# Loading most spectral weights from GpSimd's DMA queue instead of SyncE's

**Profiler page.** One profiled execution on the slowest core, in us unless ns is written; L12 is line 12 of the kernel. 1 busy time (PEld: TensorE's weight loads), 2 busy tenths in 40 slices (PEclk: granted clock), 3 DMA queues, 4 the chain that ended last, 5 costly groups with the idle time before them and its releaser, 6 DMA issues.

```text
span 1522.5 us, 22985 instructions
## 1 busy us (share of the span) xinstructions
PE 1148.3 (75%) x7926; PEld 634.0 (42%) x7926; DVE 806.1 (53%) x1231; ACT 753.2 (49%) x1003; POOL 170.9 (11%) x160
## 2 busy tenths in 40 slices
PE   8998665577947369767466976645979996889996
PEld 3444352254435136436224634522643322473364
DVE  2014496257659427658644864951774542642255
ACT  2221584466768347767544776843778212013221
POOL 1000011112001102101110110110132000000021
PEclk8788887789888779798777978877989997855698
DMA  2104468530337851054874023794000000000000
GB/s 64 28 1 140 89 183 236 127 130 1 73 83 234 215 130 60 16 104 141 230 168 139 1 51 69 225 229 107 4 28 0 0 3 2 0 1 0 0 11 21
DMA packets 86307, 127.31 MB, mean 84 GB/s; under 512 B 46792, under 2 KB 46792, under 8 KB 86024
## 3 DMA queue, kind: packets, MB, share of 16 engines
q1 hardware_dynamic: 77344, 108.62, 26.6%
q10 hardware_dynamic: 8704, 16.78, 5.1%
q0 software_dynamic: 128, 0.27, 0.0%
HBM read 82.38 MB, written 9.57 MB: 60 GB/s over the span
## 4 chain that ended last, share of the span: by engine, by line
PE 36%; issue 21%; DMA 17%; DVE 15%; ACT 4%; POOL 3%; SPq 2%; DVEq 1%; POOLq 0%; ACTq 0%
DMA abuf<-stage 7%; DMA zdram<-stage 5%; DVE big L573 4%; DMA big<-zdram 4%; PE bank L1357 3%; PE bank L1363 3%; DVE eb L549 3%; PE bank L1256 3%; PE bank L1084 2%; PE bank L1022 2%; PE bank L1097 2%; PE bank L1011 2%; PE bank L1348 2%; PE bank L1040 2%; PE bank L1300 2%
## 5 line engine op out<-in xcount | busy, mean ns | idle before, releaser
L1167 PE MATMUL bank<-cst,abuf 128*128 128x256 f32 x512 | 139.9, 403 | 35.3 <-DMA abuf<-stage 35.3
L1120 PE MATMUL bank<-big,cst 128*128 128x512 f32 x96 | 75.5, 923 | 117.0 <-DMA big<-zdram 115.3
L589 DVE BATCH_NORM_STATS2 stats<-hbuf 128x6 f32<-128x512 f32 x128 | 85.6, 689 | 143.8 <-ACT hbuf L917 140.5
L1167 PEld LDWEIGHTS bank<-cst,abuf 128*128 128x128 f32 x512 | 104.0, 204 | 105.0 <-issue 53.6
L1108 PE MATMUL bank<-cst,abuf 128*128 128x128 f32 x512 | 86.6, 329 | 75.4 <-DMA abuf<-stage 39.6
L1125 PE MATMUL bank<-hbuf,lcst 128*128 128x512 f32 x256 | 130.4, 599 | 0.0
L892 ACT ACTIVATE big<-bank 64x256 f32<-64x256 f32 x128 | 81.3, 635 | 72.4 <-PE bank L1108 71.3
L1108 PEld LDWEIGHTS bank<-cst,abuf 128*128 128x128 f32 x512 | 75.9, 231 | 95.1 <-DMA abuf<-stage 43.1
L573 DVE COPY big<-bank 64x256 f32<-64x256 f32 x128 | 79.4, 620 | 57.9 <-PE bank L1108 56.6
L909 ACT ACTIVATE stage<-bank 128x512 f32<-128x512 f32 x64 | 37.2, 594 | 146.6 <-PE bank L1120 111.8
L537 DVE TENSOR_SCALAR rb<-xd,tv 128x512 f32<-128x512 f32 x128 | 99.5, 818 | 14.9 <-DVE xd L531 11.5
(11 more groups left out here) (260 smaller groups left out, 1912.3 us busy)
## 6 DMA issues: line engine op xcount, KB each, us to landing
big<-wspec SPq DMA_DIRECT2D x128, 512.0 KB, 5.4
abuf<-stage SPq DMA_DIRECT2D x64, 256.0 KB
abuf<-stage ACTq DMA_DIRECT2D x64, 256.0 KB
zdram<-stage SPq DMA_DIRECT2D x256, 32.0 KB, 3.5
big<-zdram SPq DMA_DIRECT2D x48, 128.0 KB, 9.4
abuf<-toks SPq DMA_DIRECT2D x8, 256.0 KB, 3.8
posb<-pos SPq DMA_DIRECT2D x8, 256.0 KB, 11.2
stage<-zdram SPq DMA_DIRECT2D x16, 128.0 KB, 2.9
```

The source lines that it names most:

```text
L589: V.bn_stats(stats[:, q, :], hbuf[:, q % BP, 512 * (q // BP):512 * (q // BP + 1)]).then_inc(o_stats, 1)
L1167: ins = mm(banks[OB[q % NO]][:, 256 * h:256 * (h + 1)], abuf[:, 2 * xg + h, P * bp:P * (bp + 1)], c("idft_y"), start=False, stop=(h == 1))
```

**Starting point.**

| | before |
|---|---|
| time, median of 3 runs | 1527.17 us (1526.38 to 1530.32) |
| span of the profiled execution | 1522.5 us |
| PE busy | 1148.3 us (75%) |
| DVE busy | 806.1 us (53%) |
| ACT busy | 753.2 us (49%) |
| POOL busy | 170.9 us (11%) |
| queue q1 (SP's) | 108.62 MB, 26.6% of 16 engines' span |
| queue q0 (software, GpSimd's) | 0.27 MB, 0.0% |

**Task.**

```python
def _spectral_conv(h, w1, w2):
    xf = jnp.fft.rfft2(h)
    top = jnp.einsum('bixy,ioxy->boxy', xf[:, :, :M1, :M2], w1)
    bot = jnp.einsum('bixy,ioxy->boxy', xf[:, :, -M1:, :M2], w2)
    ...
    return jnp.fft.irfft2(of, s=(h.shape[-2], h.shape[-1]))
...
for l in range(LAYERS):
    sc = _spectral_conv(h, w1r[l] + 1j * w1i[l], w2r[l] + 1j * w2i[l])
    pw = jnp.einsum('bihw,oi->bohw', h, pw_w[l]) + pw_b[l][None, :, None, None]
    y = sc + pw
    ...
    h = jax.nn.gelu(y, approximate=False)
```

**Modification.** The first eight tiles of a layer stay with SP. The other 24 are issued by GpSimd, two behind the mix of each of the first 12 `ky`, on semaphores of their own (`w_more`). GpSimd's sums of the text units now stand between these loads at fixed places: one before the first step, one behind every second step, the rest after the last. TensorE waits for `w_in` or `w_more`, by the number of the tile.

```diff
-        w_in = [sem(f"w_in{i}") for i in range(NW)]
+        w_in = [sem(f"w_in{i}") for i in range(NW)]; w_more = [sem(f"w_more{i}") for i in range(NW)]
...
                     for ky in READ_Z[step]:
                         z_read(ky)
-                    for n in range(2 * step + NW, min(2 * step + NW + 2, 2 * KY)):
-                        weights(n)
...
-                for m in range(UNITS):
-                    if m == 4:
-
+                def weights(n):
+
+                    used = pool.snap(32 * l + n + 1)
+                    pool.wait_ge(mix_mm, used)
+                    pool.dma_start(wring[:, n % NW, :], wspec[bass.ds(2 * KY * l + n, 1)].rearrange("l p n -> (l p) n")
+                                   ).then_inc(w_more[n % NW], 16)
+
+                unit_sum(0)
+                for ky in range(KY):
+                    for n in range(2 * ky + NW, min(2 * ky + NW + 2, 2 * KY)):
+                        weights(n)
+                    if ky == 4:
                         pool.wait_ge(h_ready, 16 * l + 16)
                         pool.dma_start(lcst[:, :], lconst[bass.ds(l, 1)].rearrange("l p n -> (l p) n")).then_inc(lc_in, 16)
+                    if ky % 2 == 1:
+                        unit_sum(1 + ky // 2)
+                for m in range(1 + KY // 2, UNITS):
                     unit_sum(m)
...
-                            pe.wait_ge(w_in[n % NW], 16 * (2 * KY // NW * l + n // NW + 1))
+                            if n < NW:
+                                pe.wait_ge(w_in[n], 16 * (l + 1))
+                            else:
+                                pe.wait_ge(w_more[n % NW], 16 * ((2 * KY // NW - 1) * l + n // NW))
```

**Forecast.** It took the 16 shared DMA engines, 78% busy, and the DRAM round trip to bound the mix stage's second half. A gain of 6.5 us a layer, 26 us in four, gave 1527 - 26 = 1501 us, range 1465 to 1542.

**After the run.** The edit hardly moved the run time (+0.36%).

The changed kernel took 1531.27 us (median of 20 runs, 1525.89 to 1537.58); the kernel before, in runs beside it, 1525.32 us (20 runs). The ratio is 1.0036, with a 95% interval of 1.0022 to 1.0050: slower by some 6 us. The profiled execution of the changed kernel spans 1532.1 us.

What follows compares the result with a forecast made beforehand.

Steps and rivals of the forecast that it cites:

- The chain of the second half of the mix runs through the round trip by DRAM: Mix stage, second half: a store took 7.15 us to land, two reads of it 10.36 and 10.92 us.
- The prediction's sum: Mix stage: store and two reads falling to their medians, 3.7 + 7.5 + 8.0, about 19 us a layer.
- The late reads are slow because they stand in one queue behind weights: Mix stage, second half: late reads queue behind 512 KB weight tiles; the median for early reads is 2.9 us.
- a third of the possible gain: Mix stage: of about 19 us a layer, 6.5 us taken as gained, 26 us in four layers.
- this competition: Mix stage: GpSimd issues the new tile just ahead of that mix's store, so they compete; gain cut to a third.
- Stores gain as well: Mix stage, second half: a store off the weights' queue falls from 7.15 us to the 3.5 us median at best.
- In the first half nothing can be gained: Mix stage, first half: VectorE carries the chain, so no gain there.
- GpSimd's issues and late sums are off the path: GpSimd, 11% busy: 24 issues of 0.56 us, nothing on the path apart from some late sums.
- the 13 us a layer of the prediction: GpSimd: cost of 24 issues of 0.56 us each in a layer.
- The other side: Software queue slower or holding back stores, TensorE waiting for weights: 5 us more a layer, 1547 us; chance of slower 0.27.
- some 5 us: Mix stage: TensorE's wait for weights, against 21.7 us for the late stores and reads.

**Why the prediction was wrong.**

The measured 1531 us lies within the stated range of 1465 to 1542 us, but the forecast was 1501 us, a gain of 26 us, and the kernel lost 6. The main cause is that the last eight weight tiles of a layer, on a queue of their own, overtook the reads that TensorE was waiting for: the first late read of a layer took 18.5 to 19.3 us and not 10.4 to 13.2. With these eight tiles alone on GpSimd's queue the kernel took 1533.1 us against 1527.5 before (1.0038, 1.0021 to 1.0056), the whole loss; with the other 16 alone 1527.5 us (1.0006, 0.9986 to 1.0026); with all 24 there, but the last six issued only when the reads had landed, 1520.6 us (0.9948, 0.9926 to 0.9970).

Point by point:

- *The chain of the second half of the mix runs through the round trip by DRAM.* Right for the reads. The sum over the four layers of TensorE's wait for the first late read goes with the time, apart from differences that lie within the noise:

| kernel | wait for the first late read, four layers | time |
|---|---|---|
| last six tiles held back | 7.2 + 7.6 + 7.8 + 6.5 = 29.2 us | 1520.6 us |
| new order of sums, all tiles on SP | 49.7 us | 1527.2 us |
| first 16 tiles on GpSimd | 51.7 us | 1527.5 us |
| before | 13.4 + 12.5 + 14.4 + 13.4 = 53.7 us | 1525.3 and 1527.5 us |
| the change | 16.8 + 17.6 + 17.6 + 17.1 = 69.2 us | 1531.3 us |
| last eight tiles on GpSimd | 67.2 us | 1533.1 us |

TensorE's wait for all late reads together went from 115.3 us before to 123.8 us in the change, and to 90.0 us with the last six tiles held back. The prediction's sum also gave 3.7 us of a layer to a store ahead of the read. That term has no place there: the read of frequencies 4 and 5 waits for the stores of these frequencies, and not for the store of frequency 8 that the chain shows in front of it.

- *The late reads are slow because they stand in one queue behind weights; off that queue they share the engines packet by packet with them, and a third of the possible gain comes of it.* This is the step that failed, and in sign. That weights slow the read is right: with none beside it, it took 4.4 to 6.5 us. But they were for the most part not ahead of it. The packets of weights (128 to a tile) that moved between the issue of the read of frequency 5 and its landing, by layer:

| kernel | packets of weights | of tiles issued after the read | the read took |
|---|---|---|---|
| last six tiles held back | 0 | 0 | 4.4 to 6.5 us |
| before | 317 to 435 | 249 to 326 | 10.4 to 13.2 us |
| the change | 550 to 596 | 512 | 18.5 to 19.3 us |
| last eight tiles on GpSimd | 685 to 741 | 384 to 512 | 18.6 to 20.0 us |

Before, only 45 to 115 of them were of tiles issued ahead of the read; with the change it is 38 to 84, so there was little to gain from leaving the queue. What one queue did was to keep later tiles back, though not wholly: no tile issued after the read landed before it, and 249 to 326 of their 512 packets had moved. On two queues all 512 had, those of four tiles. The prediction named this competition and priced it as a smaller gain; it was a loss of 5.7 to 8.4 us in this read. Why one queue holds later tiles back only in part stays open.

- *Stores gain as well.* Not shown. VectorE's wait for them fell from 82.7 to 67.3 us in the program, but its wait for TensorE at the same copy rose from 20.3 to 40.0 us, and both together rose; in the mix stage of the second layer its wait for stores rose too, from 17.5 to 19.5 us. What was gained is the time of issue: the read of frequencies 4 and 5 was issued 2.5 us earlier in its layer, 52.0 us after the first mix, on the mean of four layers, against 54.6. This comes from the late tiles too (with them alone on GpSimd it is 52.2, with the early ones alone 54.6), since SP no longer issues two of them between the stores of frequencies 8 and 9: VectorE's copy for frequency 9 ends 48.8 to 49.4 us after the first mix in both kernels, and its stores are issued 2.2 to 3.7 us later before, and 0.2 to 0.5 us later with the change. The read gave it back and more: the transform that waits for it starts 71.7 us after the first mix, where it was 67.5. Of these 4.2 us a layer a part is regained, since the reads behind it land in the meantime; some 6 us are left in the time.

- *In the first half nothing can be gained, since VectorE carries the chain.* In keeping with it, the 16 tiles of that half moved at no gain and no cost (1.0006, 0.9986 to 1.0026).

- *GpSimd's issues and late sums are off the path.* Right. GpSimd's busy time grew by 52.6 us (170.9 to 223.5), the 13 us a layer of the prediction, and TensorE's wait for sums from 24.4 to 29.9 us; with the new order of sums and no loads on GpSimd that wait was 29.6 us and the time 1527.2 us, the same as before.

- *The other side: the software queue is slow, or weights hold back stores, so that TensorE waits for weights; 1547 us.* Half of the mechanism was there: weights held back the read, and with it the two stores issued just ahead of it, which took 14.6 and 18.3 us to land where it was 11.2 and 11.8. But TensorE's wait for weights went from 3.7 us to none, and the time of the engines for the tiles stayed the same (156 us on the software queue, 164 us before). The prediction's "some 5 us" for weights in the stage is 3.1 us in its rows; it adds 2.2 us that the matmuls waited beside the weight loads.

The Trainium skill says, in "DMA: Bandwidth & Descriptors", section "Issuing engines are not separate DMA queues", that DMAs of different issuing engines run on the same 16 DMA engines and interleave. The trace agrees: q0 and q1 held 51.2% and 24.2% of the same 16 engines in one stretch. The same page, in "Queues, rings and completion order", has each engine go round between its queues, a packet at a time. No trace here shows the turns of one engine, and what the profile counts as a packet (one row of 4096, 2048 or 256 bytes in this stage) need not be the page's packet, so how the engines chose stays open; that four later tiles moved whole before the read had landed is shown.

**What to carry to other kernels.**

One queue was here also a weak order of precedence: no tile issued after a read landed before it, while on two queues three or four of four did. Before a prefetch with slack gets a queue of its own, look for the short transfers that the bottleneck waits for, and ask what will now run beside them; the second queue ran on the same 16 engines. If it is to pay, hold the prefetch back until those transfers have landed: here that made 1.0036 into 0.9948 with the same bytes on the same queue. Only GpSimd's queue was tried as the second one; whether ScalarE's would do the same, no run shows.

**What the runs showed of the hardware that was not expected.**

Weights held about half of the engines' time while the first late read was out, with one queue (53.1%) as with two (50.8%); the read's time went with the number of their packets that passed before it had landed, and with none it took a third of its time with two queues (4.4 to 6.5 us against 18.5 to 19.3).

A load of 512 KB costs GpSimd 530 ns to issue, no more than one of 65.5 KB did (560 ns, which the prediction took for all), beside a VectorE that is two thirds busy. The line of the tiles in the changed kernel (ns min/median/max, first and last start us):

```profile
L408 POOL DMA_DIRECT2D big<-wspec x96: 527/530/995, 196.4 to 1008.6; - x96
```

The Trainium skill, "SBUF — State Buffer", section "SBUF: two separate sides", warns that certain VectorE copies hold up GpSimd's making of descriptors; its section "A bandwidth-pool intuition that's wrong (but worth ruling out)" gives about 3100 ns for a DMA so blocked that takes about 620 ns alone. That is the time of a whole DMA and not of its issue, so it can't be set beside these rows directly; no issue here took over 995 ns. The float32 copies of this stage come from PSUM, so the case that the page describes may not occur here.
